# A selective-scan kernel: GpSimd takes over two more state products, the skip term and two softplus steps

## The chip, the core and the metric

One Trainium2 chip, one core. The metric is device time in microseconds (us) for one execution, the median of three runs. The engines are named as in the profile: PE (TensorE matmul) and PEld (its weight loads), DVE (VectorE), ACT (ScalarE), POOL (GpSimd), SP (SyncE, which here only issues DMAs).

## What is computed

The reference is a two-layer bidirectional Mamba block, followed by an attention and a mixture of experts. Only the Mamba part is touched. For each direction:

```python
dbl = xc @ xp
dt, Bm, Cm = dbl[..., :DTR], dbl[..., DTR:DTR + DS], dbl[..., DTR + DS:]
delta = softplus(dt @ dw + db)
h = exp(delta * A) * h + (delta * xc) * Bm      # a recurrence along the sequence, DS = 16 states per channel
y = sum over the states of h * Cm  +  xc * Dpar
out = (y * silu(z)) @ op
```

Sizes: batch 8, sequence 768, width 256, inner width 512, 16 states, 2 layers with 4 directions or orders each. The softplus is made as relu(v) + a function of u = exp(-|v|): the kernel forms w = 1 + u, takes its logarithm, forms 1 - w and puts the pieces together with tmp, delta and du.

## The kernel before

The work is cut into 128 chunks (2 layers x 4 stages x 8 batches x 2 halves of 384 time steps). Every tile of a chunk holds 128 partitions x 4 blocks of channels x 384 steps, so 1536 float32 values per partition. Stages alternate between forward and backward direction; the backward ones also fetch the forward result, add it and normalise.

One round handles one chunk `cur` and goes through its 16 states `s`. Beside that each engine carries out pieces of neighbouring chunks (`nxt` is prepared, `nn` is projected and convolved, `prv` is closed), at states that the tables at the top of the file set (`ACT_U, ACT_W, ACT_LN, ACT_V = 6, 7, 8, 9` and so on). Every engine's order is written out by hand and held together by semaphores. Per state of `cur`:

- SP loads row B of the state, spread over all partitions, into one of four buffers `b_wide` (L400).
- POOL makes `dbx` = du x B (L570) for all four blocks, into one of three buffers. It may write state `s` once the scans of state `s - 3` are done.
- ACT makes the decay exp(delta x A) for block 0 to 3, one by one, into two banks in turn (`a_bank`, L930). Bank `n % 2` is free when scan `n - 2` has ended. All its other work is placed behind block 0 of a state, and `keep_low` behind block 1.
- DVE scans the four blocks (L1048), `hs` <- decay, `dbx`; there are two buffers `hs`. Behind block 0 it multiplies the previous state with C (L994): `hc` <- `hs`, `c_bank`. For state 1 (`POOL_C = 1`) POOL makes that product (L509) from a `c_wide` loaded by SP, placed behind `dbx` of state 3, and the scan of state 3 waits for it, since it writes the same `hs`.
- PE spreads row C into `c_bank` (L602) and adds `hc` onto `y_bank` through an identity (L612). At state 1 it begins `y_bank` with xc x diag(skip) (L623, `begin_y`).

For the next chunk's softplus, ACT reads the projection (L849 |v| into `delta`, L850 relu into `tmp`, two blocks at state 4, two at state 5), makes u (L855, state 6), w = 1 + u (L858, state 7), the logarithm (L862, state 8) and 1 - w (L865, state 9). POOL adds twice into `tmp` (L526, `T1`, states 8 and 10), makes `delta` (L531, state 11) and `du` (L536, state 12). The logarithm waits for the first `T1`. `gate_y` on DVE (L1000, state 1) reads `y_bank` for the previous chunk.

Tensors in SBUF begin at multiples of 32 bytes, and the blocks of du, delta, tmp, xc, b_wide and c_wide are 384 float32 apart. So all of POOL's two-input instructions read their two inputs at the same position modulo four words, but one: for `hc` <- `hs`, `c_wide` the blocks of `hs` are 385 words apart and start at word 1, so the four blocks of `hs` stand 1, 2, 3 and 0 words (modulo four) from those of `c_wide`.

Of the kernel before, what the change touches and what calls it, by code (L numbers as in the profile page):

```python
# [29 lines left out]
SLOTS = 4  # L30
PARTS = (64, 0, 32)
# [4 lines left out]
PE_SKIP, PE_LOW = 1, 2  # L36
# [3 lines left out]
PE_C_FIRST = range(2, 10)  # L40
PE_X = {1: (0,), 7: (1,), 8: (2,), 9: (3,)}
# [6 lines left out]
ACT_U, ACT_W, ACT_LN, ACT_V = 6, 7, 8, 9  # L48
# [12 lines left out]
POOL_TAPS, POOL_SKIP, POOL_ROWS = 3, 7, 11  # L61
# [3 lines left out]
SP_OUT, SP_FWD, SP_B = 6, 8, 8  # L65

# [95 lines left out]
def mamba(nc, X, ident, eps5, w):  # L162
    with ExitStack() as ctx:
        def sb(name, shape, dt=F32):
            return ctx.enter_context(nc.sbuf_tensor(name, shape, dt))

        def sem(name, per, ahead=4):
# [9 lines left out]
        w_step = sb("w_step", [NLOW, 2, DI])[DT0:]  # L177
# [11 lines left out]
        skip_diag = sb("skip_diag", [P, MC, P])  # L189
# [3 lines left out]
        xc = sb("xc", [P, 2, MC, HALF])  # L193
# [3 lines left out]
        tmp = sb("tmp", [P, MC, HALF])  # L197
# [4 lines left out]
        b_wide = sb("b_wide", [P, SLOTS, HALF])  # L202
# [41 lines left out]
        skip_set = sem("skip_set", 1)  # L244
# [29 lines left out]
        c_loaded = sem("c_loaded", 16)  # L274
        c_ready = sem("c_ready", DS - 1)
        cmul_done = sem("cmul_done", DS - 1)
        pool_cmul_done = sem("pool_cmul_done", 1)
        y_added = sem("y_added", Y)
# [70 lines left out]

        def vector_products(s):  # L350
            return s - 1 if s > POOL_C else s

        def dbx_buffer(ch, s):
            return dbx[:, (s + ch.half) % 3]
# [8 lines left out]
        def _(sp):  # L363
# [5 lines left out]
            def load_weights(l, st):  # L369
# [8 lines left out]
                    (w_step[:, back], at("dt_w")),  # L378
# [32 lines left out]
            def bring(ch):  # L411
# [5 lines left out]
                if ch.blk == 1:  # L417
# [19 lines left out]
            def round_(cur, nxt, nn, prv):  # L437
                if prv is not None:
                    bring(prv)
                for s in range(DS):  # L440
                    if cur.first and s == (SP_OUT if prv is not None else 0):
                        load_w_out(cur)
                    if s == 0:
                        load_c(cur)
# [4 lines left out]
                    if s == SP_B:  # L449
                        store_b(nxt)  # L450
                    if s + SLOTS >= DS:
# [8 lines left out]
            def end(ch, after):  # L460
                bring(ch)
                keep_fwd(ch)
# [1226 lines left out]
```

## Time and profile before

| | |
|---|---|
| median of 3 runs | 12258.98 us (12257.5 to 12259.11) |
| the profiled execution | 12257.91 us, of which the span of the records is 12256.1 us |
| first scan to last scan of the Mamba part | 134.7 to 10826 us |
| DVE busy in that stretch | 10517 us of 10694 |
| PE, POOL, ACT busy in that stretch | 9975, 9623, 8044 us |

How to read the rows below: "busy" is the time an engine works, "idle before" the time it stood still right before an instruction, and the arrow names what ended it. In a timeline a row merges consecutive instructions of one group (x4 is four of them); its first number is the start, its second the length. Consecutive instructions on DVE, ACT and POOL overlap a little in the records (the end of one lies behind the start of the next), so the distance from start to start, called a slot in the prediction, is a little shorter than the mean length of one.

### The profile page before, as it was taken

What the parts mean: (1) busy time and instruction counts of PE and PEld (TensorE: products, weight loads), DVE (VectorE), ACT (ScalarE), POOL (GpSimd) and SP (SyncE); (2) the same over time, 40 slices, a digit from 0 to 9 for tenths busy, and PEclk for the clock granted to TensorE, in tenths of its full rate; (3) what the DMA queues carried; (4) which work ended last, traced back from release to release, by engine and by line L of the source; (5) the groups of instructions that cost most, each with busy time, mean ns of one, the idle gap of its engine ahead of it and who ended that gap; (6) DMA issues with size and microseconds to landing.
All of it is one profiled execution on the core that took longest, in us unless ns stands there. A gap on an engine that the chain in (4) does not pass through costs nothing. (4 is left out here: it accounts for less than half of the span.)

```text
span 12256.1 us, 147114 instructions
## 1 busy us (share of the span) xinstructions
PE 11274.9 (92%) x31734; PEld 5645.2 (46%) x31734; DVE 11099.0 (91%) x11556; ACT 8460.2 (69%) x16133; POOL 9688.1 (79%) x3157
## 2 busy tenths in 40 slices
PE   7999999999999999989999999999999999976899
PEld 3444444444444444444444444444444444444577
DVE  6999999999999999999999999999999999955333
ACT  6777777777777777777777777777777777731232
POOL 5888989998988999988888899998888999930000
PEclk9999999999999999999999999999999999987999
DMA  2111111111111111111111111111111111110000
GB/s 60 47 46 47 47 55 52 48 52 54 46 48 45 54 53 51 49 51 50 46 46 47 53 52 52 49 56 48 46 47 47 55 53 52 48 33 0 4 8 10
DMA packets 427594, 553.53 MB, mean 45 GB/s; under 512 B 87456, under 2 KB 407888, under 8 KB 426720
## 3 DMA queue, kind: packets, MB, share of 16 engines
q1 hardware_dynamic: 426720, 544.23, 15.0%
q8 instruction: 261, 4.28, 0.1%
q14 instruction: 613, 5.02, 0.1%
HBM read 493.68 MB, written 50.38 MB: 44 GB/s over the span
## 5 line engine op out<-in xcount | busy, mean ns | idle before, releaser
L570 POOL TENSOR_TENSOR dbx<-du,b_wide 128x1536 f32<-128x1536 f32 x2048 | 7038.4, 3449 | 727.7 <-DVE hs L1048 720.3
L1048 DVE TENSOR_TENSOR_SCAN hs<-a_bank,dbx 128x384 f32<-128x384 f32 (+1 forms) x7936 | 6967.5, 936 | 249.1 <-ACT a_bank L930 218.1
L930 ACT ACTIVATE a_bank<-delta,decay 128x384 f32<-128x384 f32 x7936 | 4497.8, 582 | 2262.7 <-DVE hs L1048 2223.9
L612 PE MATMUL y_bank<-hc,ident 128*128 128x512 f32 x12288 | 5650.3, 596 | 0.0
L612 PEld LDWEIGHTS y_bank<-hc,ident 128*128 128x128 f32 x12288 | 2286.2, 190 | 2517.0 <-issue 2278.0
L994 DVE TENSOR_TENSOR hc<-hs,c_bank 128x1536 f32<-128x1536 f32 x1920 | 3315.5, 1727 | 1.1 <-PE c_bank L602 0.8
L632 PE MATMUL prep_bank<-X,w_in 128*128 128x384 f32 x4144 | 1499.7, 495 | 209.9 <-DVE hs L1048 190.0
L668 PE MATMUL prep_bank<-xin,tap_diag 128*128 128x384 f32 x3120 | 1114.0, 493 | 60.5 <-ACT prep_bank L817 53.4
L632 PEld LDWEIGHTS prep_bank<-X,w_in 128*128 128x128 f32 x4144 | 749.1, 190 | 808.9 <-DVE hs L1048 274.6
L602 PE MATMUL c_bank<-bc_parts,pick 112*128 112x384 bf16 x1920 | 634.3, 330 | 396.2 <-DVE hc L994 392.5
L526 POOL TENSOR_TENSOR tmp<-tmp,du 128x1536 f32<-128x1536 f32 x258 | 889.6, 3448 | 8.6 <-ACT du L855 6.9
L668 PEld LDWEIGHTS prep_bank<-xin,tap_diag 128*128 128x128 f32 x3120 | 575.5, 189 | 651.6 <-ACT prep_bank L817 234.3
L602 PEld LDWEIGHTS c_bank<-bc_parts,pick 112*128 112x128 bf16 x1920 | 185.8, 97 | 1145.1 <-DVE hc L994 965.9
L713 PE MATMUL prep_bank<-sz,w_out 128*128 128x384 f32 x2048 | 702.5, 486 | 3.8 <-issue 3.8
L509 POOL TENSOR_TENSOR hc<-hs,c_wide 128x1536 f32<-128x1536 f32 x128 | 405.8, 3171 | 312.3 <-DVE hs L1048 312.3
L1418 POOL TENSOR_TENSOR held<-X,n 128x768 f32<-128x768 f32 x16 | 29.3, 1831 | 713.2 <-DVE n L1569 713.2
L1644 DVE SCALAR_TENSOR_TENSOR acc<-y_out,weight,acc 128x256 f32<-128x256 f32 x384 | 162.2, 478 | 467.5 <-PE y_out L1485 467.5
L713 PEld LDWEIGHTS prep_bank<-sz,w_out 128*128 128x128 f32 x2048 | 374.8, 189 | 233.4 <-issue 28.2
L1412 POOL MEMSET moe_mean_w<- 128x128 f32 x1 | 0.2, 204 | 587.2 <-POOLq L1079 587.2
L690 PE MATMUL prep_bank<-low,w_step 16*128 16x384 f32 x1032 | 402.0, 508 | 56.7 <-ACT xin L790 55.2
L536 POOL TENSOR_TENSOR du<-delta,xc 128x1536 f32<-128x1536 f32 x129 | 445.3, 3452 | 0.1
L531 POOL TENSOR_TENSOR delta<-delta,tmp 128x1536 f32<-128x1536 f32 x129 | 445.3, 3452 | 0.1
(166 smaller groups left out, 9731.7 us busy)
## 6 DMA issues: line engine op xcount, KB each, us to landing
b_wide<-bc_scratch SPq DMA_DIRECT2D x2052, 192.0 KB, 3.0
c_wide<-bc_scratch SPq DMA_DIRECT2D x128, 192.0 KB, 3.6
fwd_scratch<-fo SPq DMA_DIRECT2D x64, 384.0 KB, 2.5
fwd_in<-fwd_scratch SPq DMA_DIRECT2D x64, 384.0 KB, 3.4
res_scratch<-fo SPq DMA_DIRECT2D x32, 384.0 KB, 2.9
res_in<-res_scratch SPq DMA_DIRECT2D x32, 384.0 KB, 3.9
w_in<-in_L_conv_in_proj SPq DMA_DIRECT2D x9, 1024.0 KB, 5.6
bc_scratch<-low SPq DMA_DIRECT2D x129, 48.0 KB, 2.6
```

Of the source, the lines that this page charges most:

```text
L526: nc.gpsimd.tensor_tensor(tmp[:, :, :], tmp[:, :, :], du[:, half], ALU.add).then_inc(relu_step.sem, 1)
L531: nc.gpsimd.tensor_tensor(delta[:, half], delta[:, half], tmp[:, :, :], ALU.add).then_inc(delta_ready.sem, 1)
L536: nc.gpsimd.tensor_tensor(du[:, half], delta[:, half], xc[:, half], ALU.mult).then_inc(du_ready.sem, 1)
L570: nc.gpsimd.tensor_tensor(dbx_buffer(cur, s)[:, :, 1:], du[:, cur.half], wide(b_wide[:, s % SLOTS, :]), ALU.mult).then_inc(dbx_ready.sem, 1)
L602: nc.tensor.matmul(c_bank[:, 0:HALF], pick[:, s:s + 1].broadcast_to([NLOW, P]), bc_parts[:, ch.half, :], start=True, stop=True).then_inc(c ...
L612: last = nc.tensor.matmul(y_bank[:, c:c + 512], ident[:, :], flat[:, c:c + 512], start=False, stop=(s == DS - 1), skip_group_check=True)
L632: last = nc.tensor.matmul(to, w_in[:, ch.back, k, m * P:(m + 1) * P], rhs, start=(k == 0), stop=(k == KC - 1))
L668: last = nc.tensor.matmul(CONV[m], tap_diag[:, tap - 1, m, :], xin[:, m, tap:tap + HALF], start=False, stop=(tap == DCONV - 1), skip_group ...
L713: last = nc.tensor.matmul(OUT[k], w_out[:, m, k * P:(k + 1) * P], turned(ch, sz[:, ch.half, m, :]), start=(m == 0), stop=(m == MC - 1))
L930: return nc.scalar.activation(decay_bank(n)[:, 1:1 + HALF], delta[:, ch.half, c, :], ACT.Exp, scale=decay[:, ch.back, c, s:s + 1])
L994: nc.vector.tensor_tensor(hc[:, s % 2], hs[:, s % 2, :, 1:], wide(c_bank[:, 0:HALF]), ALU.mult).then_inc(cmul_done.sem, 1)
L1048: nc.vector.tensor_tensor_scan(hs[:, s % 2, c, first:], decay_bank(n)[:, first:1 + HALF], dbx_buffer(cur, s)[:, c, first:], 0.0, ALU.mult, ...
```

## The change

- `dbx` gets a fourth buffer: POOL may write state `s` once the scans of `s - 4` are done.
- `POOL_C = (1, 6, 11)`: POOL makes three of the sixteen products with C, each placed behind `dbx` of state k + 2; DVE makes thirteen. The scan of state k + 2 waits for the product of state k. SP loads `c_wide` three times.
- The skip term leaves PE (`begin_y` and the diagonal matrix are gone). ACT multiplies xc with skip into `tmp` (states 14 and 15), POOL adds it onto the product of state 1 (`add_skip`, state 3), and PE adds that product only then, ahead of its other work of state 3.
- w = 1 + u and 1 - w move from ACT to POOL (states 8 and 10), w ahead of the first `T1`.
- ACT's closing, seeding and the second block of each pair of the projection's reads move from behind block 0 to behind block 1. In state 1 DVE's gate and product move behind block 2.
- Tensors are moved against each other: `xc`, `tmp`, `b_wide`, `fwd_in` start two words later, `c_wide` three words later, and the blocks of `hs` are 388 words apart. After that the two inputs of nearly all of POOL's two-input instructions stand two words apart modulo four.
- To make room, `res_in` shares `fwd_in` (its load moves to state 14, behind the normalisation's first step), and `w_step` has one buffer in place of two, loaded at state 9 of the round before a new stage needs it.

```diff
-POOL_C = 1
+POOL_C = (1, 6, 11)
-POOL_DELTA, POOL_DU = 11, 12
+POOL_W, POOL_V, POOL_DELTA, POOL_DU = 8, 10, 11, 12
...
+        def sb_apart(name, *dims):
+            ...
+            flat = sb(name, [P, APART + size])[:, APART:]
...
-        c_wide = sb("c_wide", [P, HALF])
-        dbx = sb("dbx", [P, 3, MC, 1 + HALF])
-        hs = sb("hs", [P, 2, MC, 1 + HALF])
+        c_wide = sb("c_wide", [P, 3 + HALF])[:, 3:]
+        dbx = sb("dbx", [P, 4, MC, 1 + HALF])
+        hs = sb("hs", [P, 2, MC, HS_PITCH])[:, :, :, 0:1 + HALF]
...
+            def add_skip(ch):
+                k = POOL_C[0]
+                pool.wait_ge(skip_made.sem, skip_made.at(ch.g, MC))
+                pool.wait_ge(pool_cmul_done.sem, pool_cmul_done.at(ch.g, 1))
+                nc.gpsimd.tensor_tensor(hc[:, k % 2], hc[:, k % 2], tmp[:, :, :], ALU.add).then_inc(skip_added.sem, 1)
...
+                    if n == 0 and s == POOL_W:
+                        wait_apart(pool, u_ready, g, 1, passed)
+                        nc.gpsimd.tensor_scalar(delta[:, half], du[:, half], 1.0, 1.0, ALU.add, ALU.mult
+                                                ).then_inc(w_ready.sem, 1)
+                    if n == 1 and s == POOL_V:
+                        wait_apart(pool, w_ready, g, 1, passed)
+                        wait_apart(pool, ln_ready, g, 1, passed)
+                        nc.gpsimd.tensor_scalar(delta[:, half], delta[:, half], -1.0, 1.0, ALU.mult, ALU.add
+                                                ).then_inc(v_ready.sem, 1)
...
-                    states = s - 2 + (cur.half == 0 and s < 2)
-                    pool.wait_ge(scan_done.sem, scan_done.at(g, MC * states))
+                    pool.wait_ge(scan_done.sem, scan_done.at(g, MC * (s - 3)))
...
-                    if s == POOL_C + 2:
-                        times_c(cur)
+                    if s - 2 in POOL_C:
+                        times_c(cur, s - 2)
+                    if s - 2 == POOL_C[0]:
+                        add_skip(cur)
                     prepare(s, nxt)
...
+                    if s in (POOL_C[0] + 1, POOL_C[0] + 2):
+                        add_state(cur, s - 2)
                     beside(s, cur, nxt, nn, prv)
-                    if s == PE_SKIP:
-                        begin_y(cur)
...
-                    if s == POOL_C + 2:
-                        dve.wait_ge(pool_cmul_done.sem, pool_cmul_done.at(g, 1))
+                    if s - 2 in POOL_C:
+                        dve.wait_ge(pool_cmul_done.sem, pool_cmul_done.at(g, pool_products(s - 1)))
...
-                        if c == (1 if s == DVE_GATE else 0):
+                        if c == (2 if s == DVE_GATE else 0):
```

## Rows read from the trace of the kernel before

**Rows 1.** Stretches: PE, PEld, DVE, ACT, POOL busy; clock, DMA share, GB/s.

```profile
1471.00:2808.00 1337.00, 1250.35 (x3420) 600.53 (x3418) 1317.53 (x1310) 1017.40 (x1955) 1225.68 (x402) 1.00 0.18 52
...
2808.00:4145.00 1337.00, 1249.92 (x3417) 597.25 (x3418) 1319.20 (x1296) 999.33 (x1934) 1190.53 (x380) 1.00 0.16 48
```

**Rows 2.** Groups of instructions on DVE: count, busy us, mean ns, idle before.

```profile
L994 DVE TENSOR_TENSOR hc<-hs,c_bank 128x1536 f32<-128x1536 f32 x1920 | 3315.5, 1727 | 1.1 <-PE c_bank L602 0.8
```

**Rows 3.** Timeline of DVE in a forward chunk, to state 4.

```profile
3465.59 1.73 DVE L994 TENSOR_TENSOR hc<-hs,c_bank 128x1536 f32<-128x1536 f32 x1
3467.24 3.49 DVE L1048 TENSOR_TENSOR_SCAN hs<-a_bank,dbx 128x384 f32<-128x384 f32 x4
3470.65 0.93 DVE L1048 TENSOR_TENSOR_SCAN hs<-prep_bank,dbx 128x384 f32<-128x384 f32 x1
3471.49 1.73 DVE L1000 TENSOR_TENSOR sz<-y_bank,sz 128x1536 f32<-128x1536 f32 x1
3473.14 1.74 DVE L994 TENSOR_TENSOR hc<-hs,c_bank 128x1536 f32<-128x1536 f32 x1
3474.80 0.94 DVE L1048 TENSOR_TENSOR_SCAN hs<-prep_bank,dbx 128x384 f32<-128x384 f32 x1
3475.67 5.37 DVE L1048 TENSOR_TENSOR_SCAN hs<-a_bank,dbx 128x384 f32<-128x384 f32 x6
3480.96 1.73 DVE L994 TENSOR_TENSOR hc<-hs,c_bank 128x1536 f32<-128x1536 f32 x1
3482.60 3.54 DVE L1048 TENSOR_TENSOR_SCAN hs<-a_bank,dbx 128x384 f32<-128x384 f32 x4
3486.06 1.73 DVE L994 TENSOR_TENSOR hc<-hs,c_bank 128x1536 f32<-128x1536 f32 x1
3488.23 3.50 DVE L1048 TENSOR_TENSOR_SCAN hs<-a_bank,dbx 128x384 f32<-128x384 f32 x4 [0.44 <-ACT a_bank L930]
```

**Rows 4.** The gate's instructions in nine consecutive forward chunks, then in six backward ones.

```profile
L1000 DVE TENSOR_TENSOR sz<-y_bank,sz x9: 1728/1728/1728, 3224.0 to 3883.9; 128x1536 f32<-128x1536 f32 x9
...
L1000 DVE TENSOR_TENSOR sz<-y_bank,sz x6: 1728/1728/1729, 4553.6 to 4971.5; 128x1536 f32<-128x1536 f32 x6
```

**Rows 5.** Groups of instructions on POOL, by shape: count, busy us, mean ns, idle before.

```profile
L570 POOL TENSOR_TENSOR dbx<-du,b_wide 128x1536 f32<-128x1536 f32 x2048 | 7038.4, 3449 | 727.7 <-DVE hs L1048 720.3 <-DMA b_wide<-bc_scratch 6.2 <-issue 1.2
...
L509 POOL TENSOR_TENSOR hc<-hs,c_wide 128x1536 f32<-128x1536 f32 x128 | 405.8, 3171 | 312.3 <-DVE hs L1048 312.3
L517 POOL TENSOR_TENSOR low<-low,bc_parts 64x384 f32<-64x384 f32 x258 | 235.6, 913 | 26.7 <-ACT bc_parts L834 26.7
L544 POOL TENSOR_TENSOR fo<-fo,fwd_in 128x768 f32<-128x768 f32 x64 | 116.3, 1818 | 46.7 <-ACT fwd_in L904 46.7
...
L485 POOL TENSOR_TENSOR tap_diag<-ident,taps 128x512 f32<-128x512 f32 x27 | 27.6, 1051 | 7.1 <-DMA w_low<-in_L_conv_x_proj 7.1
L501 POOL TENSOR_TENSOR w_out<-w_out,row_mean 128x1024 f32<-128x1024 f32 x8 | 15.1, 1892 | 0.9
...
L476 POOL TENSOR_SCALAR_AFFINE_SELECT pick<-pick 112x16 bf16<-112x16 bf16 x3 | 0.6, 198 | 0.4
L125 POOL TENSOR_SCALAR_AFFINE_SELECT ident<-ident 128x128 f32<-128x128 f32 x1 | 0.3, 292 | 0.2 <-POOL ident L122 0.2
```

**Rows 6.** Timeline of POOL in forward chunks: states 11 and 12, then states 0 to 3.

```profile
3431.22 3.44 POOL L570 TENSOR_TENSOR dbx<-du,b_wide 128x1536 f32<-128x1536 f32 x1
3434.63 3.45 POOL L531 TENSOR_TENSOR delta<-delta,tmp 128x1536 f32<-128x1536 f32 x1
3438.05 3.44 POOL L570 TENSOR_TENSOR dbx<-du,b_wide 128x1536 f32<-128x1536 f32 x1
3441.45 3.44 POOL L536 TENSOR_TENSOR du<-delta,xc 128x1536 f32<-128x1536 f32 x1
...
3476.76 3.17 POOL L509 TENSOR_TENSOR hc<-hs,c_wide 128x1536 f32<-128x1536 f32 x1 [1.55 <-DVE hs L1048]
```

**Rows 7.** Groups of instructions on ACT, by shape.

```profile
L930 ACT ACTIVATE a_bank<-delta,decay 128x384 f32<-128x384 f32 x7936 | 4497.8, 582 | 2262.7 <-DVE hs L1048 2223.9 <-issue 1.6
L817 ACT ACTIVATE prep_bank<-xin,conv_bias,taps 128x384 f32<-128x384 f32 x520 | 349.6, 672 | 8.3 <-ACT fwd_in L904 1.6
L850 ACT ACTIVATE tmp<-prep_bank,step_bias 128x384 f32<-128x384 f32 x516 | 299.2, 580 | 0.0
...
L865 ACT ACTIVATE delta<-delta 128x1536 f32<-128x1536 f32 x129 | 192.8, 1495 | 0.0
...
L862 ACT ACTIVATE du<-delta 128x1536 f32<-128x1536 f32 x129 | 189.3, 1467 | 2.1 <-POOL tmp L526 2.1
```

**Rows 8.** Timeline of PE in the same forward chunk, states 2 and 3.

```profile
3481.37 2.74 PE L612 MATMUL y_bank<-hc,ident 128*128 128x512 f32 x6
3483.94 0.33 PE L602 MATMUL c_bank<-bc_parts,pick 112*128 112x384 bf16 x1
3484.72 1.55 PE L690 MATMUL prep_bank<-low,w_step 16*128 16x384 f32 x4 [0.45 <-ACT xin L790]
3486.20 2.84 PE L612 MATMUL y_bank<-hc,ident 128*128 128x512 f32 x6
```

More of the change, by code:

```diff
@@ L165, in sb @@
             return ctx.enter_context(nc.sbuf_tensor(name, shape, dt))
+        def sb_apart(name, *dims):
+            size = 1
+            for d in dims:
+                size *= d
+            flat = sb(name, [P, APART + size])[:, APART:]
+            return flat.rearrange("p (a n) -> p a n", a=dims[0]) if len(dims) == 2 else \
+                flat.rearrange("p (a b n) -> p a b n", a=dims[0], b=dims[1])
         def sem(name, per, ahead=4):
@@ L348, in projected, with pool_products @@
             return ap[:, ::-1, ::-1] if ch.back else ap
+        def pool_products(s):
+            return len([k for k in POOL_C if k < s])
         def vector_products(s):
-            return s - 1 if s > POOL_C else s
+            return s - pool_products(s)
         def dbx_buffer(ch, s):
-            return dbx[:, (s + ch.half) % 3]
+            return dbx[:, s % 4]
         def decay_bank(n):
@@ L442, in round_ @@
                         load_w_out(cur)
-                    if s == 0:
-                        load_c(cur)
+                    for n, k in enumerate(POOL_C):
+                        if s == (k - 3 if n else 0):
+                            load_c(cur, k)
                     if s + SLOTS < DS:
@@ L450, in round_ @@
                         store_b(nxt)
+                    if nn.first and s == SP_STEP:
+                        wait_apart(sp, step_made, nxt.g, MC, passed)
+                        load_w_step(nn.l, nn.st) if nn.st else load_w_step(NL - 1, 0)
+                    if prv is not None and s == SP_RES:
+                        bring_res(prv)
                     if s + SLOTS >= DS:
@@ L580, in round_ @@
                         set_taps(nn)
-                    if nxt.first and s == POOL_SKIP:
-                        set_skip(nxt)
             def end(ch, after):
@@ L825, in read_z, with read_step @@
                 nc.scalar.copy(by_time(to) if ch.blk == 1 else to, projected(ch, ZP[m])).then_inc(z_read.sem, 1)
+            def read_step(ch, m):
+                g, half, back = ch.g, ch.half, ch.back
+                if m == 0:
+                    act.wait_ge(skip_added.sem, skip_added.at(g - 1, 1))
+                    act.wait_ge(delta_ready.sem, delta_ready.at(g, 0))
+                    act.wait_ge(weights_loaded.sem, weights_loaded.at(ch.stage, 16 * NW))
+                    act.wait_ge(a_ready.sem, a_ready.at(g - 1, 0))
+                act.wait_ge(step_made.sem, step_made.at(g, m + 1))
+                nc.scalar.activation(delta[:, half, m, :], STEP[m], ACT.Abs, bias=step_bias[:, back, m:m + 1])
+                nc.scalar.activation(tmp[:, m, :], STEP[m], ACT.Relu, bias=step_bias[:, back, m:m + 1]
+                                     ).then_inc(step_read.sem, 1)
             def keep_low(ch):
@@ L855, in prepare @@
                     nc.scalar.activation(du[:, half], delta[:, half], ACT.Exp, scale=-1.0).then_inc(u_ready.sem, 1)
-                if s == ACT_W:
-                    act.wait_ge(u_ready.sem, u_ready.at(g, 1))
-                    nc.scalar.activation(delta[:, half], du[:, half], ACT.Identity, bias=1.0).then_inc(w_ready.sem, 1)
                 if s == ACT_LN:
```

167 lines of the change are left out of this document (88 added, 79 removed).

## The prediction

> **What bounds the kernel now.** I read the busy times by stretch first, then the groups of DVE, then its timeline. In two whole stages DVE is busy 2637 of 2674 us, PE 2500, POOL 2416, ACT 2017 [rows 1]: DVE sets the pace, and POOL has about 10% of room. From start to start, four scans take 3.41 us (3467.24 to 3470.65) and a product 1.65 us (3471.49 to 3473.14 for the gate, 3465.59 to 3467.24 for a product) [rows 3], although a product's own length is 1.73 [rows 2]. 64 scans, 15 products and the gate are 54.6 + 24.8 + 1.65 = 81.0 us. The gate returns every 659.9 / 8 = 82.5 us in forward chunks and every 417.9 / 5 = 83.6 us in backward ones [rows 4]; mean 83.0. The remaining 1.5 us of a forward chunk are short waits for ACT such as the 0.44 us in state 4 [rows 3]; backward chunks add two small additions. In the text all sums are per chunk, times 128, against the profiled execution's 12257.9 us, which lies 1.1 us under the median.
>
> **DVE.** Two of 15 products go: 2 x 1.65 = 3.3 us, 422 us in all, if nothing else becomes late. That is the most that the change can bring: 11,836 us.
>
> **What a two-input instruction costs POOL when its inputs stand two words apart.** No row shows it; it carries the forecast, so I bound it from both sides. With both inputs at the same position, 1536 elements take 3449 ns and 768 take 1818: 2.124 ns an element and 185 ns fixed [rows 5]. Where one input is a value repeated, so that only one stream runs on, 1024 take 1892 and 512 take 1051: 1.643 ns an element [rows 5]. `low` with a bf16 partner is in between, (913 - 185) / 384 = 1.90. The product with C, whose four blocks stand 1, 2, 3 and 0 words apart, takes 3171 [rows 5]: less 185 fixed and 816 for the block at 0, the other three share 2170 ns. Three readings: all three distances are alike, 723 ns a block, 3.08 us an instruction; distance 2 costs what a single stream costs, 631 ns, and 1 and 3 share the rest evenly (769 each), 1892 + 512 x 1.643 = 2.73 us; distances 1 and 3 are as dear as 0, and 2 costs 538 ns, 2.34 us. I take 2.73: it is the only one that rests on a rate which another row shows, and 1.64 ns has the look of a floor, since two quite different instructions have it. Ends: 2.34 and 3.45 (distance 2 brings nothing by itself). From start to start it is 0.04 less (3.41 for 3.45 [rows 6]): 2.69.
>
> The Trainium skill ("SBUF — State Buffer", Specifications (TRN2)) has SBUF lines of 16 bytes and a penalty for each crossing to a new line, which would fit four words; the rows agree as far as the position matters at all.
>
> **1 + u and 1 - w on POOL.** One input, 1536 elements. The nearest one-input rows are the selects of `ident` and `pick`: (292 - 198) / 112 = 0.84 ns an element [rows 5], so 292 + 1408 x 0.84 = 1.47 us, slot 1.43. Upper bound: as dear as two inputs, 2.73. I take 1.47.
>
> **POOL's sum** is harmless: 16 `dbx`, 3 products, `add_skip`, 2 T1, delta, du are 24 x 2.69 = 64.6, the two new steps 2.9, the two `low` 1.8, the backward steps at most 3.6: 73 us of 83. The order is not harmless.
>
> **Where the wait goes: from product 6 to product 11.** POOL can't start product 6 before scan 6 has ended, and DVE can't start the scans of state 13 before product 11 has ended. Between these, POOL has in its order: product 6, 1 + u, T1, dbx 9, dbx 10, 1 - w, T1, dbx 11, delta, dbx 12, du, dbx 13, product 11: eleven two-input and two one-input instructions, 11 x 2.69 + 2 x 1.43 = 32.45 us. With 0.35 for the hand-overs (the last scan of state 1, the first of the six that begin at 3475.67, ends 0.94 later, and POOL's product starts 0.15 us after that, at 3476.76 [rows 3, 6]; the rest is the overlap of the records at both ends), 32.8. DVE in the same stretch has states 7 to 12: 6 x 3.41 + 4 products (7 to 10) x 1.65 = 27.1 us. So DVE waits 5.7 us where it saves 3.3. A fourth `dbx` buffer doesn't help: the wait is for `hs`, of which there are two. In backward chunks DVE's small additions fall in this stretch and cost nothing more.
>
> Inside this stretch lies a second path: the logarithm on ACT (state 8, behind block 0) now waits for product 6, 1 + u and T1, 2.69 + 1.43 + 2.69 = 6.8 us after scan 6; plus 1.47 for itself, 0.58 for the next decay [rows 7] and 0.4 of hand-overs, the scan of block 1 of state 8 starts 9.2 us after scan 6, in place of 3.41 + 0.85 + 1.65 = 5.9. From there DVE needs 3 x 0.85 + 4 x 3.41 + 3 x 1.65 = 21.1 us to state 13: 30.3, less than 32.8. This path is covered, and ends last if POOL's instructions are fast.
>
> **The rest of the round**, states 13 to 6: ten states and nine products (12 to 15, 0, 2 to 5) and the gate: 34.1 + 16.5 = 50.6 us. POOL's other pieces fit: from product 1 to the start of product 6 it has 7 x 2.69 + 0.9 = 19.7 us against DVE's 17.1 + 6.6 = 23.7. `add_skip` ends 2 x 2.69 + 0.3 = 5.7 us after scan 1; PE reaches state 3 only behind product 2, 3.41 + 0.85 + 1.65 = 5.9 us after it. But PE now adds state 1 ahead of the step projection. Before, that addition began at 3481.37, row C of state 3 at 3483.94 and the projection at 3484.72 [rows 8]. Now state 3 begins on PE when product 2 ends, 3480.96 + 1.73 = 3482.7 [rows 3], then come 0.2 for row C and 2.57 for the addition (3481.37 to 3483.94), and the projection begins at 3485.5, 0.8 us later. ACT has one pair of reads (2 x 0.58 [rows 7]) behind block 0 and one behind block 1; block 1's decay comes as late as before, block 2's is then 0.8 us late: 0.44 + 0.8 = 1.2 us of waits in state 4.
>
> **What costs nothing.** On PE `begin_y` leaves (12 short matmuls), covered before and after by DVE. ACT loses 2 x 1.5 us and gains four multiplications of 0.58 to 0.67 each [rows 7], in states 14 and 15, where it waits for scans (2263 us of idle [rows 7]); if that cover were gone they would cost 2.6. SP issues two more loads of `c_wide`; behind each waits a load of `b_wide` for four states later, and POOL is over 10 us from needing it. The shared `fwd_in` and single `w_step` make waits of SP, with `b_wide` loads behind them, once per backward chunk and once per stage; POOL needed the end of such loads for 6 us in the whole run [rows 5].
>
> **Sum.** 32.8 + 50.6 + 1.2 = 84.6 us against 83.0: 1.6 x 128 = 205 us. Forecast 12,465 us.
>
> **Rivals.** (A) is the forecast; with half a microsecond of error in the 1.2 and 0.35 it spans 12,330 to 12,600.
> (B) Faster: distance 2 costs 538 ns a block (2.34 us, slot 2.30). POOL's stretch is 25.3 + 2.9 + 0.35 = 28.5; the logarithm's path then ends last, 2.3 + 1.43 + 2.3 + 2.45 + 21.1 = 29.6. 29.6 + 50.6 + 1.2 = 81.4, so 12,050 us; it decides from a slot under (83.0 - 50.6 - 1.2 - 0.35 - 2.86) / 11 = 2.55. For it: the product's row allows it. Against: it would beat the single-stream rate.
> (C) All non-zero distances alike, 3.08 us: 33.4 + 3.2 + 50.6 + 1.2, and one more wait for dbx 4 (product 1, `add_skip`, dbx 4 are 9.5 us against DVE's 8.5), 89.4: 13,080 us.
> (D) The one-input steps cost 2.73: 2 x 1.26 more, 12,790 us.
> (E) The shift of the tensors does nothing, 3.45 us: 37.5 + 3.2 + 50.6 + 1.2 + 2.1 = 94.6: 13,740 us.
>
> The Trainium skill ("GPSIMD Engine Reference", Instruction dispatch) calls about 2.5 cycles an element the floor for two inputs, at 1.2 GHz; an estimate by it is 1536 x 2.5 / 1.2 + 185 ns = 3.39 us, nearly rival (E). The trace speaks against it: the product's row and the repeated-value rows lie under it (1.94 and 1.64 ns against 2.08).
>
> **Chances.** A 0.46, B 0.26, C 0.12, D 0.09, E 0.07. A 0.2% step (25 us) is what can be told from no change; of A 0.06 fall within it and 0.02 under it, of B 0.02 within it. Faster 0.26, same 0.08, slower 0.66. The range takes in B's price and C's and leaves out E and B's far end: 12,040 to 13,090.
>
> **What would show it.** The length of `dbx` on POOL first: 2.73 (A), 2.34 (B), 3.08 (C), 3.45 (E). The two one-input steps at 1.47. DVE's waits in state 13 for POOL's product, some 2 to 3 us, and in state 8 behind block 0 for a decay of ACT, some 3 us, which POOL's lateness causes. The gate's return every 84.6 us, with forward and backward chunks alike. The forecast falls if POOL's instruction is shorter than 2.58 us, or if DVE has no wait in states 8 to 13.

## The result, and the profile after

The changed kernel takes 12878.78 us (median; 12875.94 to 12886.1) against 12258.24 us: a ratio of 1.0507, interval 1.0489 to 1.0526, so it is slower by 620 us or 4.85 us a chunk. The forecast was 12,465 us. The direction and the place of the loss were forecast, its size was not: the forecast loss of 207 us is a third of the measured one.

POOL's groups by shape, the lines that answer to [rows 5]:

```profile
L608 POOL TENSOR_TENSOR dbx<-du,b_wide 128x1536 f32<-128x1536 f32 x2048 | 5908.9, 2902 | 96.1 <-DVE hs L1099 94.4 <-issue 1.6
...
L540 POOL TENSOR_TENSOR hc<-hs,c_wide 128x1536 f32<-128x1536 f32 x384 | 1115.6, 2905 | 1560.8 <-DVE hs L1099 1560.8
L566 POOL TENSOR_TENSOR tmp<-tmp,du 128x1536 f32<-128x1536 f32 x258 | 750.4, 2909 | 0.0
L528 POOL TENSOR_TENSOR hc<-hc,tmp 128x1536 f32<-128x1536 f32 x128 | 371.7, 2904 | 10.0
...
L557 POOL TENSOR_SCALAR delta<-delta 128x1536 f32<-128x1536 f32 x129 | 190.4, 1476 | 1.8 <-ACT du L898 1.8
L552 POOL TENSOR_SCALAR delta<-du 128x1536 f32<-128x1536 f32 x129 | 190.0, 1473 | 6.7 <-ACT du L894 6.7
```

A two-input instruction takes 2.90 us (before 3.45, forecast 2.73), a one-input step 1.47 (forecast 1.47). POOL now stands 1560.8 us in front of its products with C: it has time to spare, and DVE waits for it all the same.

Two whole stages, to be read beside [rows 1], then the gates, beside [rows 4]:

```profile
1557.00:2975.00 1418.00, 1250.07 (x3223) 591.24 (x3222) 1285.42 (x1286) 1019.40 (x1999) 1230.68 (x483) 0.97 0.18 54
...
2975.00:4393.00 1418.00, 1250.15 (x3170) 590.01 (x3169) 1268.68 (x1258) 986.16 (x1958) 1189.72 (x457) 0.95 0.17 50
```

```profile
L1051 DVE TENSOR_TENSOR sz<-y_bank,sz x16: 1728/1732/1734, 3145.9 to 4469.4; 128x1536 f32<-128x1536 f32 x16
...
L1051 DVE TENSOR_TENSOR sz<-y_bank,sz x14: 1730/1732/1758, 4645.3 to 5788.9; 128x1536 f32<-128x1536 f32 x14
```

A stage of 1337 us takes 1418. DVE works 2554 of 2836 us where it worked 2637 of 2674. The gate returns every 1323.5 / 15 = 88.2 us in forward chunks and every 1143.6 / 13 = 88.0 us in backward ones (before 82.5 and 83.6).

The list of waits (us in total, how many, the longest):

```profile
DVE hs L1099 <- ACT a_bank L976: 727.7, 509, 82.2
...
ACT du L898 <- POOL tmp L566: 502.1, 129, 4.6
...
DVE hs L1099 <- POOL hc L540: 349.8, 128, 3.9
...
PE y_bank L654 <- POOL hc L540: 260.4, 121, 3.7
ACT xc L836 <- PE prep_bank L698: 249.5, 350, 4.4
...
DVE hs L1099 <- POOL dbx L608: 59.5, 51, 15.7
...
DVE hc L1045 <- PE c_bank L640: 43.5, 53, 2.1
```

DVE's wait for ACT is the largest, but ACT itself waits for POOL: the logarithm (`du`, L898) stands 502.1 us for `tmp`. Of DVE's 727.7 us, 375 lie in state 8 behind block 0, one wait in each of the 128 rounds; 82.2 are one wait at the start, which the kernel before has too. PE waits 260.4 us for POOL's products. The late POOL shows up under three names.

DVE's timeline in forward chunks, to be read beside [rows 3]:

```profile
3524.17 7.11 DVE L1099 TENSOR_TENSOR_SCAN hs<-a_bank,dbx 128x384 f32<-128x384 f32 x8
3531.19 1.73 DVE L1045 TENSOR_TENSOR hc<-hs,c_bank 128x1536 f32<-128x1536 f32 x1
3536.22 3.50 DVE L1099 TENSOR_TENSOR_SCAN hs<-a_bank,dbx 128x384 f32<-128x384 f32 x4 [3.30 <-ACT a_bank L976]
...
3551.39 6.32 DVE L1099 TENSOR_TENSOR_SCAN hs<-a_bank,dbx 128x384 f32<-128x384 f32 x7
3561.51 0.96 DVE L1099 TENSOR_TENSOR_SCAN hs<-a_bank,dbx 128x384 f32<-128x384 f32 x1 [3.80 <-POOL hc L540]
...
3568.28 1.75 DVE L1045 TENSOR_TENSOR hc<-hs,c_bank 128x1536 f32<-128x1536 f32 x1 [0.75 <-PE c_bank L640]
...
3571.24 2.65 DVE L1099 TENSOR_TENSOR_SCAN hs<-a_bank,dbx 128x384 f32<-128x384 f32 x3 [0.34 <-ACT a_bank L976]
...
3578.92 1.75 DVE L1045 TENSOR_TENSOR hc<-hs,c_bank 128x1536 f32<-128x1536 f32 x1
3580.74 3.51 DVE L1099 TENSOR_TENSOR_SCAN hs<-a_bank,dbx 128x385 f32<-128x385 f32 x4
...
3585.86 1.73 DVE L1051 TENSOR_TENSOR sz<-y_bank,sz 128x1536 f32<-128x1536 f32 x1
...
3597.87 2.66 DVE L1099 TENSOR_TENSOR_SCAN hs<-a_bank,dbx 128x385 f32<-128x385 f32 x3 [0.88 <-ACT a_bank L976]
```

There are five waits in this round: 3.30 in state 8 behind block 0 (the logarithm), 3.80 in state 13 (POOL's product 11), then 0.75 and 0.34 in state 14 and 0.88 in state 3 of the next chunk. The work of a round is 54.6 + 13 x 1.65 + 1.65 = 77.7 us; with these waits 86.8. The last 1.4 us of 88.2 lie in gaps too small for the list, as the 1.82 us from 3578.92 to 3580.74 where 1.65 is usual.

POOL in the same stretch:

```profile
3526.97 2.90 POOL L540 TENSOR_TENSOR hc<-hs,c_wide 128x1536 f32<-128x1536 f32 x1 [3.86 <-DVE hs L1099]
3529.85 1.47 POOL L552 TENSOR_SCALAR delta<-du 128x1536 f32<-128x1536 f32 x1
3531.29 2.90 POOL L566 TENSOR_TENSOR tmp<-tmp,du 128x1536 f32<-128x1536 f32 x1
3534.15 5.76 POOL L608 TENSOR_TENSOR dbx<-du,b_wide 128x1536 f32<-128x1536 f32 x2
...
3555.63 2.90 POOL L608 TENSOR_TENSOR dbx<-du,b_wide 128x1536 f32<-128x1536 f32 x1
3558.49 2.90 POOL L540 TENSOR_TENSOR hc<-hs,c_wide 128x1536 f32<-128x1536 f32 x1
```

It runs without a gap from 3526.97 to 3561.39, and DVE goes on at 3561.51. Just ahead of the stretch it had stood 3.86 us waiting for DVE, since product 6 can't be made earlier.

### The profile page after: what moved, and what is told of

Same layout as the page of the kernel before. It is cut to its first block and busy times, and to the rows that moved or that the text cites. A ratio compares the mean times of both kernels' runs of the same rounds, so it can differ in the third digit from the quotient of the medians.

```text
span 12884.3 us, 145533 instructions
## 1 busy us (share of the span) xinstructions
PE 11261.5 (87%) x29942; PEld 5567.9 (43%) x29942; DVE 10750.8 (83%) x11300; ACT 8398.7 (65%) x16391; POOL 9694.0 (75%) x3790
## 5 line engine op out<-in xcount | busy, mean ns | idle before, releaser
L1099 DVE TENSOR_TENSOR_SCAN hs<-a_bank,dbx 128x384 f32<-128x384 f32 (+1 forms) x7936 | 7027.5, 940 | 1189.0 <-ACT a_bank L976 727.7
L654 PE MATMUL y_bank<-hc,ident 128*128 128x512 f32 x12288 | 5939.2, 621 | 265.1 <-POOL hc L540 260.4
L608 POOL TENSOR_TENSOR dbx<-du,b_wide 128x1536 f32<-128x1536 f32 x2048 | 5908.9, 2902 | 96.1 <-DVE hs L1099 94.4
L976 ACT ACTIVATE a_bank<-delta,decay 128x384 f32<-128x384 f32 x7936 | 4591.8, 582 | 1894.7 <-DVE hs L1099 1841.1
L654 PEld LDWEIGHTS y_bank<-hc,ident 128*128 128x128 f32 x12288 | 2380.0, 199 | 2976.2 <-issue 2454.6
L1045 DVE TENSOR_TENSOR hc<-hs,c_bank 128x1536 f32<-128x1536 f32 x1664 | 2881.5, 1732 | 45.0 <-PE c_bank L640 43.5
L540 POOL TENSOR_TENSOR hc<-hs,c_wide 128x1536 f32<-128x1536 f32 x384 | 1115.6, 2905 | 1560.8 <-DVE hs L1099 1560.8
L662 PE MATMUL prep_bank<-X,w_in 128*128 128x384 f32 x4144 | 1599.6, 521 | 188.7 <-DVE hs L1099 167.2
L566 POOL TENSOR_TENSOR tmp<-tmp,du 128x1536 f32<-128x1536 f32 x258 | 750.4, 2909 | 0.0
L898 ACT ACTIVATE du<-delta 128x1536 f32<-128x1536 f32 x129 | 191.4, 1484 | 502.1 <-POOL tmp L566 502.1
L836 ACT COPY xc<-prep_bank 128x384 f32<-128x384 f32 x520 | 249.0, 479 | 256.0 <-PE prep_bank L698 249.5
```

Source lines behind the costliest of these rows:

```text
L540: nc.gpsimd.tensor_tensor(hc[:, k % 2], hs[:, k % 2, :, 1:], wide(c_wide[:, :]), ALU.mult).then_inc(pool_cmul_done.sem, 1)
L566: nc.gpsimd.tensor_tensor(tmp[:, :, :], tmp[:, :, :], du[:, half], ALU.add).then_inc(relu_step.sem, 1)
L608: nc.gpsimd.tensor_tensor(dbx_buffer(cur, s)[:, :, 1:], du[:, cur.half], wide(b_wide[:, s % SLOTS, :]), ALU.mult).then_inc(dbx_ready.sem, 1)
L654: last = nc.tensor.matmul(y_bank[:, c:c + 512], ident[:, :], flat[:, c:c + 512], start=(s == 0), stop=(s == DS - 1))
L662: last = nc.tensor.matmul(to, w_in[:, ch.back, k, m * P:(m + 1) * P], rhs, start=(k == 0), stop=(k == KC - 1))
L976: return nc.scalar.activation(decay_bank(n)[:, 1:1 + HALF], delta[:, ch.half, c, :], ACT.Exp, scale=decay[:, ch.back, c, s:s + 1])
```

## The experiments

The baselines were 12258.93 us for the first four runs, then 12257.49, 12257.82 and 12258.08 us for the next groups of four, four and two. Diffs are against the changed kernel, but for the second. A "round" is one chunk's 16 states; 64 rounds are forward and 64 backward. Where waits are given by state, they were counted in the run's trace.

**1. All inputs at the same position again.** Is POOL's instruction the lever at all?

```diff
-APART = 2
-HS_PITCH = 388
+APART = 0
+HS_PITCH = 385
-        c_wide = sb("c_wide", [P, 3 + HALF])[:, 3:]
+        c_wide = sb("c_wide", [P, HALF])
```

> The changed kernel with the tensors in their old places (no shift, blocks of hs 385 words apart). Theory (the way from product 6 to product 11 on POOL sets the round, 34.7 us of it now): POOL's two-input instructions return to 3.45 us and its products to 3.17; the stretch takes 9 x 3.41 + 2 x 3.13 + 2.9 + 0.35 = 40.2 us, 5.4 more, and dbx 4 behind product 1 and the skip addition comes 1.3 us later: 6.7 x 128 = 860 us, about 13,740 us. Rival (the loss lies with ACT's new order and PE's held queue, and POOL's speed matters little): under 13,100 us.

13852.6 us, ratio 1.1301 (1.1278 to 1.1323). POOL's group:

```profile
L608 POOL TENSOR_TENSOR dbx<-du,b_wide 128x1536 f32<-128x1536 f32 x2048 | 7017.6, 3448 | 9.3 <-DVE hs L1099 6.5 <-issue 1.4
```

The length rises from 2902 to 3448 ns and the time by 974 us, 7.6 us a chunk. The eleven two-input instructions between product 6 and product 11 make 5.4 of it: nine are 0.546 us longer, the two products with C 0.27 (2905 to 3173 ns). The other 2.2 us lie in the rest of the round, where DVE's waits for `dbx` (281.2 us, 59.5 in the changed kernel) and for PE's row C (164.3, 43.5 in the changed kernel) grew. The price of POOL's instruction is the lever, with more than the stretch hanging on it.

**2. The shifts alone, in the kernel before.** `APART = 2` and `HS_PITCH = 388` for the same tensors, nothing else.

```diff
-        c_wide = sb("c_wide", [P, HALF])
+        c_wide = sb("c_wide", [P, 3 + HALF])[:, 3:]
-        hs = sb("hs", [P, 2, MC, 1 + HALF])
+        hs = sb("hs", [P, 2, MC, HS_PITCH])[:, :, :, 0:1 + HALF]
```

> The kernel before with the tensors shifted and nothing else. Theory: POOL's two-input instructions go from 3.45 to 2.90 us, its waits for scans grow by as much, and the time stays within 0.2% of before, since DVE sets the pace. Rival (the shift disturbs DVE's or PE's reading of the moved tensors, and that is part of the loss): slower by over 0.5%, with longer scans or products.

12231.73 us, ratio 0.9979 (0.9969 to 0.9989).

```profile
L580 POOL TENSOR_TENSOR dbx<-du,b_wide 128x1536 f32<-128x1536 f32 x2048 | 5935.6, 2905 | 1978.1 <-DVE hs L1058 1961.5 <-DMA b_wide<-bc_scratch 12.4 <-issue 2.1
```

With 0.54 us less for each of its 20 instructions at the same position in a chunk the kernel gains only 27 us: what POOL saved became its idle time (1978.1 us ahead of `dbx`, 727.7 before [rows 5]). The shift pays here only where POOL is waited for.

**3. Softplus steps ahead of product 6.** `prepare` moves in front of the products 6 and 11 in POOL's order; product 1 and `add_skip` stay first. If POOL's order, not its load, makes the loss, much comes back.

```diff
-                    if s - 2 in POOL_C:
+                    if s - 2 == POOL_C[0]:
                         times_c(cur, s - 2)
-                    if s - 2 == POOL_C[0]:
                         add_skip(cur)
                     prepare(s, nxt)
+                    if s - 2 in POOL_C[1:]:
+                        times_c(cur, s - 2)
```

> The changed kernel, where POOL in state 8 makes 1 + u and the first T1 ahead of product 6, in its wait for scan 6, and product 6 only then. Theory: the stretch loses 1.43 + 2.87 us and gains 0.6 for a product that starts late: 3.7 us a chunk, 12,400 us, and DVE's wait of 3.3 us for ACT in state 8 goes. Rival (ACT's new order and PE's held queue): 12,800 us or more.

12374.5 us, ratio 1.0094 (1.0078 to 1.0111). The same instructions in another order: 504 us come back. DVE's waits:

```profile
DVE hs L1100 <- POOL hc L540: 374.5, 134, 3.3
DVE hs L1100 <- ACT a_bank L977: 261.3, 279, 86.0
```

The wait for ACT falls from 727.7 to 261.3 us and the one in state 8 is gone, so it was POOL's lateness with 1 + u and T1. The stretch behind product 6 is now the shorter by 3.9 us (31.0 against 34.8), the rest of the round stays.

**4. 1 + u and 1 - w back on ACT**, at its states 7 and 9, off POOL.

```diff
+                if s == ACT_W:
+                    act.wait_ge(u_ready.sem, u_ready.at(g, 1))
+                    nc.scalar.activation(delta[:, half], du[:, half], ACT.Identity, bias=1.0).then_inc(w_ready.sem, 1)
```

(and the same for 1 - w, with both POOL steps taken out)

> The changed kernel with 1 + u and 1 - w back on ACT in states 7 and 9. Theory: the stretch loses 2 x 1.43 us, to 31.9: 2.9 x 128 = 365 us less, 12,510 us. State 7 has no product of DVE as cover, so 1 + u on ACT makes a wait of about 1.2 us there, which lies inside the stretch and costs nothing. Rival (ACT has too little room, which is why the steps moved): 12,850 us or more.

12517.74 us, ratio 1.0213 (1.0196 to 1.023): 361 us back for 2 x 1.43 = 2.86 us of the stretch, 366 us by the sum. On that path each microsecond counts in full, and ACT had the room.

**5 to 8. Which product costs what.** Only the tuple `POOL_C` changes; DVE makes the others.

```diff
-POOL_C = (1, 6, 11)
+POOL_C = (1,)
```

> The changed kernel with product 1 alone on POOL, as before; all else as changed. Theory (the stretch between products 6 and 11): DVE has its 15 products again and neither end of the stretch exists; 83.0 us a chunk as before, and 0.4 to 0.8 us of waits in states 3 and 4 from the skip addition: 12,310 to 12,360 us. Rival (the skip term, the two steps on POOL and ACT's order carry a good part of the loss by themselves): over 12,500 us.

> The changed kernel with products 1 and 6 on POOL, 11 back on DVE. Theory: the long stretch has no end, but 1 + u, T1 and the logarithm still stand behind product 6, so DVE waits some 3.3 us for a decay in state 8 and saves 1.65: about 1.5 us a chunk over before, 12,450 us. Rival (the number of products on POOL matters, not where they stand): the same time as with 1 and 11.

> The changed kernel with products 1 and 11 on POOL, 6 back on DVE. Theory: POOL runs ahead from state 3 on, 1 + u and T1 are early again, and between product 1 and 11 POOL needs 17 x 2.87 + 0.9 + 2.9 + 0.35 = 52.9 us against DVE's 11 x 3.41 + 9 x 1.65 = 52.4, so almost nothing is lost: 1.65 saved, 0.4 to 0.8 lost in states 3 and 4, 12,140 us. Rival (the number of products matters, not where they stand): the same time as with 1 and 6.

> The changed kernel with products 1 and 13 on POOL. Theory: product 13 stands behind dbx 15, past the softplus steps, where POOL has 9 us to spare before product 1 of the next chunk: 12,140 us, as with 1 and 11 or a little less. Rival (PE, which is held until POOL's late product, passes the delay on to the convolution in state 14): a loss of 1 us a chunk more, 12,270 us.

| POOL makes | us | ratio to before | against (1) |
|---|---|---|---|
| 1 | 12218.3 | 0.9968 (0.9956 to 0.9981) | |
| 1, 6 | 12587.48 | 1.0268 (1.0251 to 1.0286) | +369 |
| 1, 11 | 12103.26 | 0.9874 (0.9858 to 0.9891) | -115 |
| 1, 13 | 12194.0 | 0.9949 (0.9933 to 0.9966) | -24 |
| 1, 6, 11 | 12878.78 | 1.0507 (1.0489 to 1.0526) | +661 |

Without the two products the change is a small gain, where I had expected a loss of some 50 to 100 us. Product 11 alone gains, 55% of the 211 us that a product costs DVE (1.65 x 128). Product 6 alone loses, 330 us against the kernel before where I had expected 190. Most of it is one wait in state 8, which DVE's timeline of the kernel with (1, 6) shows at the length of that in the changed one:

```profile
3530.26 3.51 DVE L1099 TENSOR_TENSOR_SCAN hs<-a_bank,dbx 128x385 f32<-128x385 f32 x4 [3.30 <-ACT a_bank L976]
```

That wait is 378.9 us in all. It is not the whole: a wait for ACT in state 10 of the backward rounds (92.3 us, none with product 1 alone) and one for PE's row C in state 11 of forward rounds (33.6 us) came with it.

Product 13 ends at 12194.0 us where 12,140 was expected. DVE waits for ACT in state 14 in every round, behind block 0 and again behind block 1, 155 us in all, where it had no such wait with (1). That state has no product of DVE left to cover what else ACT does there. The trace shows the waits and their place; that the missing cover is the cause was not tested by itself.

Products 6 and 11 together cost 661 - 369 + 115 = 407 us more than their effects added: only then does the stretch from product 6 to product 11 exist, with a wait inside it and one at its end. With (1, 11) the waits of DVE are not far from those of the kernel before (218 us for ACT, 25 for `dbx`):

```profile
DVE hs L1099 <- ACT a_bank L976: 200.6, 202, 85.1
...
DVE hs L1099 <- POOL dbx L608: 71.1, 63, 15.9
```

**9. PE adds POOL's products 6 and 11 one state later.** PE's addition of product 11 waits for POOL, then row C of state 13 comes late; I thought that a later place would free PE.

```diff
+                    if s - 2 in POOL_C[1:]:
+                        add_state(cur, s - 2)
-                    if s > POOL_C[0] + 1:
+                    if s > POOL_C[0] + 1 and s - 1 not in POOL_C:
                         add_state(cur, s - 1)
```

> The changed kernel, where PE adds products 6 and 11 of POOL one state later, together with the product after them, so that its queue is not held by POOL. Theory: POOL's stretch stays, with DVE's waits in states 8 and 13, but what PE's held queue passes on (0.75 us before a product and two waits of 0.34 us for ACT in state 14 and 15) goes: 1 to 1.5 us a chunk, 12,690 to 12,750 us. Rival (those waits come from ACT's and POOL's own order): 12,850 us or more.

13198.4 us, ratio 1.0767 (1.0749 to 1.0785): 320 us slower than the changed kernel, where I expected it faster. DVE's waits and PE's timeline:

```profile
DVE hs L1101 <- ACT a_bank L978: 615.8, 400, 85.7
DVE hs L1101 <- POOL hc L540: 455.5, 128, 3.9
DVE hc L1047 <- PE y_bank L654: 307.2, 120, 4.4
```

```profile
3561.25 0.50 PE L640 MATMUL c_bank<-bc_parts,pick 112*128 112x384 bf16 x1 [2.75 <-DVE hc L1047]
3561.55 6.76 PE L654 MATMUL y_bank<-hc,ident 128*128 128x512 f32 x12
```

PE stood idle all the same (2.75 us, now for DVE's product, which stands behind the scan that waits for POOL), and then two additions came in one piece, 6.76 us, while DVE waited for its `hc` to be read: a new wait of 307.2 us.

**10. Inputs one word apart in place of two**, to see which reading of the distances holds.

```diff
-APART = 2
+APART = 1
-        c_wide = sb("c_wide", [P, 3 + HALF])[:, 3:]
+        c_wide = sb("c_wide", [P, 2 + HALF])[:, 2:]
```

> The changed kernel with the tensors one word apart in place of two (c_wide two words in, to keep it one from hs). Of the mixed product's 3171 ns the fixed part and the blocks at 0 and at 2 words (185, 816, 680) leave 1490 for distances 1 and 3. If both are alike, 745 ns a block and 3.16 us an instruction: by the stretch's eleven instructions, 0.26 us longer each, 2.8 us a chunk and 0.8 in state 4, some 13,330 us. If distance 1 is as good as 2, 2.90 us and 12,879; if it is as dear as 0, 3.45 us and 13,800.

13053.41 us, ratio 1.0649 (1.0628 to 1.067). POOL's groups:

```profile
L608 POOL TENSOR_TENSOR dbx<-du,b_wide 128x1536 f32<-128x1536 f32 x2048 | 5913.8, 2905 | 126.6 <-DVE hs L1099 124.9 <-issue 1.7
...
L566 POOL TENSOR_TENSOR tmp<-tmp,du 128x1536 f32<-128x1536 f32 x258 | 885.5, 3432 | 0.0
```

`dbx`, whose second input stands one word ahead of the first, is as fast as at two. T1, where the first stands one ahead (the second three, modulo four), is nearly as slow as at zero. The readings of the prediction all fall, and so do the three answers of the expectation: distances 1 and 3 aren't alike. Two T1 in the stretch, 2 x 0.53 x 128 = 135 us, make most of the 175 us by which this kernel is slower.

**11. POOL makes 1 and 11 and PE adds product 11 late** (the edit of 9 with `POOL_C = (1, 11)`).

> Products 1 and 11 on POOL, as in an earlier run (12,103 us), and PE adds product 11 one state later. Theory: PE waited little for POOL there, since POOL's stretch is short by no more than half a microsecond: at most 0.3 us a chunk, 12,065 to 12,103 us. Rival (PE's queue limits this kernel now): below 12,050 us.

12388.94 us, ratio 1.0108 (1.0091 to 1.0125): 286 us slower than (1, 11) with the early addition, where I had expected a small gain. 191.6 us of DVE's waits are new ones for `y_bank`. The late addition costs by itself.

**12. Products 1, 4 and 13, steps on ACT, late additions.** The three products far apart; beside the line below, the edits of 4 and 9.

```diff
-POOL_C = (1, 6, 11)
+POOL_C = (1, 4, 13)
```

> Three products on POOL, but spread (1, 4 and 13), 1 + u and 1 - w on ACT, late additions on PE. Theory: no stretch between two products is longer on POOL than on DVE, so the products' 3.3 us are kept; but states 5 and 14 have no product of DVE as cover and ACT has 2.3 and 2 us of other work there, some 2 us of waits in all: 12,080 us. If ACT's waits were covered: 11,890 us. Rival (three products are too many wherever they stand): over 12,250 us.

12414.51 us, ratio 1.0128 (1.0111 to 1.0145). Missed as well (12,080 us expected), with 273.8 us of waits for `y_bank`. The late addition is in it, and the places weren't tried without it, so whether three products can gain anywhere stays open. One part held: in states 5 and 14, which have no product of DVE as cover, DVE waits 266 us for ACT, 2.1 us a round where 2 were expected.

**13. Is it PE's clock?** Ahead of the addition of product 11 PE idles and then runs slow. PE makes row C of state 12 sixteen times, so that it has work in that gap (fifteen are needless, and the output is the same).

```diff
+FILL = 15
...
+                for _ in range(FILL if s == POOL_C[-1] + 1 else 0):
+                    nc.tensor.matmul(c_bank[:, 0:HALF], pick[:, s:s + 1].broadcast_to([NLOW, P]), bc_parts[:, ch.half, :],
+                                     start=True, stop=True)
```

> The changed kernel, where PE makes row C of state 12 sixteen times in place of once, so that it is busy while it would wait for POOL's product 11. The result is the same. In the changed kernel PE stands still for 3 us there, then adds product 11 in 4.54 us in place of 2.74, and DVE waits 0.75 us for the row C of state 13. Theory (what follows is late because the granted clock fell in PE's wait): the addition takes 2.74 us again, the 0.75 us and what comes behind it go, 0.8 to 1.2 us a chunk, 12,730 to 12,780 us. Rival (PE is late because of its place behind POOL, whatever its clock): the same as the changed kernel, 12,879 us, or slower.

12839.64 us, ratio 1.0476 (1.0459 to 1.0493), where 12,730 to 12,780 were expected. PE in the changed kernel, in a forward round, and in this one:

```profile
3558.13 0.33 PE L640 MATMUL c_bank<-bc_parts,pick 112*128 112x384 bf16 x1
3561.45 4.54 PE L654 MATMUL y_bank<-hc,ident 128*128 128x512 f32 x6 [2.99 <-POOL hc L540]
```

```profile
3540.83 2.60 PE L642 MATMUL c_bank<-bc_parts,pick 112*128 112x384 bf16 x15
3544.32 2.84 PE L658 MATMUL y_bank<-hc,ident 128*128 128x512 f32 x6 [0.72 <-POOL hc L541]
```

The filling brings the addition from 4.54 back to 2.84 us, but the kernel only 39 us, 0.3 us a chunk. That mean hides two effects of opposite sign. The gates of a forward and of a backward stage with the filling, to be read beside those of the changed kernel:

```profile
L1055 DVE TENSOR_TENSOR sz<-y_bank,sz x16: 1728/1728/1733, 3132.6 to 4439.0; 128x1536 f32<-128x1536 f32 x16
...
L1055 DVE TENSOR_TENSOR sz<-y_bank,sz x15: 1728/1730/1757, 4526.7 to 5766.8; 128x1536 f32<-128x1536 f32 x15
```

A forward round takes 1306.4 / 15 = 87.1 us in place of 88.2: the 1.1 us are what the theory said, and the two waits in state 14 (0.75 and 0.34, together 55 us over the changed kernel's forward rounds) are gone. A backward round takes 1240.1 / 14 = 88.6 in place of 88.0. There PE waits less for product 11 (in the changed kernel 1.38 us at 4796.92, and it adds it in 2.84), so there is little to mend, and the fifteen needless matmuls stand in front of row C of state 12: DVE waits 76.3 us for it in state 13 of backward rounds, which it does not in the changed kernel. So the lower clock behind PE's wait costs the changed kernel 1.1 us in each forward round, some 70 us.

**14. POOL makes 1 and 11, steps on ACT** (4 with `POOL_C = (1, 11)`), to look for a version that beats both kernels.

> Products 1 and 11 on POOL (12,103 us) with 1 + u and 1 - w back on ACT. Theory: DVE waits only 0.9 us a chunk for ACT and 0.4 for POOL in that kernel, so POOL's 2.9 us bring at most 0.3; in states 7 and 9 ACT has DVE's products as cover. 12,060 to 12,120 us. Rival (the two steps on POOL are what pays there, as ACT has too little room): 12,200 us or more.

12090.69 us, ratio 0.9864 (0.9848 to 0.9881). It beats both, but can't be told from (1, 11) with the steps on POOL (12103.26): once the stretch is gone, the steps cost nothing where they are.

## Why the prediction was right and wrong

**DVE as the bound, and the ceiling of 3.3 us a chunk.** DVE works 77.7 us a round instead of 81.0, as forecast; all the rest is waits.

**The mechanism of the stretch and its place: right.** The forecast was a stretch from scan 6 to scan 13 that POOL fills without a gap, with DVE waiting at state 13, and a second path through the logarithm in state 8. Both waits are in the timeline (3.80 and 3.30 us), the formula 11 x 2.87 + 2.86 + 0.35 gives 34.8 us, and measured from the end of the third scan at 3524.17 (3526.73, by 3 x 0.853) to 3561.51 it is 34.8; the mean of all rounds is 34.8 too, forward and backward. Experiment 3 shows that the order makes the loss (the same instructions in another order give back 504 us), 4 that the stretch sets the round, and 5 to 8 that both ends are needed for the full loss.

**The length of POOL's instruction: the first step that failed.** The prediction took "2.73: it is the only one that rests on a rate which another row shows". It is 2.90, a slot of 2.87. The reading that distance 2 costs a single stream and 1 and 3 share the rest evenly was a guess about how the product's 2170 ns were spread, and experiment 10 shows another spread: a block costs 680 ns ((2905 - 185) / 4) where the second input stands one or two words ahead of the first, and 812 to 816 where it stands three ahead or none. With 185 + 2 x 680 + 2 x 816 = 3177 this fits the 3171 of [rows 5]. Eleven slots of 0.18 are 2.0 us a chunk, some 250 us.

The Trainium skill ("GPSIMD Engine Reference", Instruction dispatch) puts the floor of two inputs near 2.5 cycles an element. At the page's 1.2 GHz the trace has 2.55 cycles with both inputs at the same position (2.124 ns) and 2.13 with the second two words ahead ((2905 - 185) / 1536 = 1.77 ns), so the figure fits the unshifted inputs and is no floor.

**The rest of the round: the second step that failed.** The prediction had 50.6 us and "1.2 us of waits in state 4". The gates return every 88.1 us, so the rest is 88.1 - 34.8 = 53.3: 1.5 us more, some 190 us. What it left out is PE, which also works in one fixed order. In forward rounds PE waited 2.99 us for product 11, then added it at the lower clock in 4.54 us; row C of state 13 came late (0.75), and so did a convolution that ACT reads (0.34). Experiment 13 took the slow clock out and both waits went, 1.1 us a forward round. In backward rounds these waits are missing; one for ACT in state 13 (37 us in all) takes part of their place. Its cause and the small gaps stay open.

**The 1.2 us in state 4: the size by luck.** The forecast put them on the step projection that ACT reads late. The trace has two other patterns. In 81 of 126 rounds DVE waits 1.0 us for ACT in state 3, and they are the very rounds in which PE's addition of state 0 runs slow:

```profile
3589.31 0.50 PE L640 MATMUL c_bank<-bc_parts,pick 112*128 112x384 bf16 x1 [2.60 <-DVE hc L1045]
3589.61 4.11 PE L654 MATMUL y_bank<-hc,ident 128*128 128x512 f32 x6
```

The projection that ACT's `keep_low` needs stands behind this addition. PE's wait of 2.60 us is for DVE's product 0, which the change moved behind block 2; no run took that move back. In the other 45 rounds the addition takes 2.74 us and DVE waits instead 0.65 for `dbx` of state 4 and 0.35 for ACT. That `dbx` wait the prediction had priced only for rival C, with a slot of 3.04; it comes at 2.87 already. The forecast's step reads may be part of the 0.35. Both patterns also stand in the kernel with product 1 alone, so they are not part of what products 6 and 11 cost.

Both failed terms, 2.0 + 1.5 = 3.5 us, lead from the forecast round of 84.6 us to 88.1. That would be 450 us; the time missed by 414 (12878.78 - 12465), as the rounds in the middle of a stage grew by 5.1 us (88.1 against 83.0) and the kernel by 4.85 a chunk.

**The logarithm's path.** It was forecast as "covered, and ends last if POOL's instructions are fast". In the changed kernel the scan of block 1 of state 8 starts 9.5 us after scan 6 (3526.73 to 3536.22; forecast 9.2) and DVE still reaches state 13 too early, so it was covered; but experiment 6 shows what it costs when it isn't.

**What costs nothing** held for `begin_y` and the four multiplications of ACT as a sum: with products 6 and 11 left out, all other edits together make a kernel of 12218.3 us, 39 faster than before, of which the shift alone brings 27. SP loads `c_wide` only once there; in the changed kernel, with three loads, POOL's products waited for scans alone.

**The rivals.** C (3.08) and E (3.45) named a larger loss through the same mechanism; the truth lay between A and C. B, a gain, fell with its condition, a slot under 2.55 us. D fell with 1.47. The sign named last, that the gate returns alike in forward and backward rounds, held (88.2 and 88.0); its 84.6 us did not.

## What to carry to other kernels

When work moves to an engine with room, don't add up the engine's total but its pieces between two hand-overs: here POOL had 12 us free in a round (1560.8 / 128) and was late in one stretch of 13 instructions between a buffer that it had to wait for and a buffer that others waited for. Product 11 alone gains, product 6 alone loses, and both together lose more than their sum, so try the pieces alone and in pairs. List every engine that waits for the late one, PE with its single order too, before a wait is priced. And read an experiment by kinds of rounds before its total: 39 us looked like nothing and was a gain of 1.1 us in one kind and a loss of 0.6 in the other.

## What the runs showed of the hardware

**POOL's two streams.** The cost of a two-input float32 instruction depends on where the inputs stand to each other modulo four words, and not evenly: 2.90 us with the second one or two words ahead, 3.43 to 3.45 with it three ahead or none (1536 elements). That the order of the inputs matters was new to me. The distances follow from the layout in the kernel, and the position of the output, which moved with `tmp` in T1, wasn't varied by itself. The period of four words, which the product's row [rows 5] fits, agrees with the 16-byte lines of the Trainium skill ("SBUF — State Buffer", Specifications (TRN2)).

**POOL with one input** took 1.47 us for 1536 elements, half of two inputs and no more than ACT's 1.495 for the same step [rows 7].

**PE after an idle gap.** Six matmuls of an addition took 4.54 us right after 2.99 us of idleness, and 2.74 without it [rows 8]. The granted clock before, over and behind that addition (us, then busy times, then the clock):

```profile
3558.00:3561.50 3.50, 0.51 (x3) 0.06 (x1) 0.00 (x0) 1.56 (x3) 3.50 (x3) 1.00 0.17 59
3561.50:3566.00 4.50, 4.50 (x7) 1.96 (x8) 4.49 (x5) 1.42 (x4) 4.50 (x3) 0.62 0.07 23
3566.00:3572.00 6.00, 6.00 (x18) 3.12 (x18) 4.91 (x5) 4.35 (x10) 6.00 (x3) 1.00 0.26 85
```

It is 0.62 in the 4.5 us behind the gap, so the lower level (1.2 GHz) for most of them, and full (2.4 GHz) again after that. With the gap filled it was 1.00 before, in and behind it. The addition of state 0 shows that the length of the wait alone doesn't tell: behind the same 2.60 us it took 2.74 us at 3501.26 and 4.11 at 3589.61. Over the whole run the granted clock fell from 0.985 to 0.950. The waits brought it down, and it made further waits in turn, the 1.1 us of a forward round above.
